# Grouped-query attention: two norms as one inside the phase, a batch at a time, and three rotated jobs in flight

**Trace summary.** How to read it: one execution, slowest core, us unless ns; L and a number is a source line. 1 busy time by engine, 2 the same in 40 slices (tenths; PEclk the granted TensorE clock), 3 DMA queues, 4 the chain that set the end, 5 groups by cost and what they waited for, 6 DMA issues and landing times. The chain is left out here.

```text
span 2730.2 us, 48785 instructions
## 1 busy us (share of the span) xinstructions
PE 2471.8 (91%) x14504; PEld 2067.4 (76%) x14504; DVE 1859.4 (68%) x4001; ACT 1503.1 (55%) x3727; POOL 1313.2 (48%) x1350
## 2 busy tenths in 40 slices
PE   5999999669999999789996999957999999969998
PEld 2788888558888888678885676746888888858887
DVE  5788888657777777645555555576777777745555
ACT  2566666357777776533332445445777777623333
POOL 2566666256757575223333333345666666513332
PEclk8999999789999999989998798978999999979999
DMA  1000000100000000023331000010000000013332
GB/s 34 14 9 13 9 13 7 45 6 27 28 5 28 5 15 1 13 89 109 108 108 45 1 1 1 0 42 20 24 18 15 19 15 3 1 50 111 111 109 83
DMA packets 100044, 92.47 MB, mean 34 GB/s; under 512 B 12018, under 2 KB 89122, under 8 KB 99876
## 3 DMA queue, kind: packets, MB, share of 16 engines
q1 hardware_dynamic: 99876, 90.45, 10.5%
HBM read 89.09 MB, written 1.32 MB: 33 GB/s over the span
## 5 line engine op out<-in xcount | busy, mean ns | idle before, releaser
L299 POOL TENSOR_TENSOR f0g_prob<-f0g_prob,f0g_rinv 128x128 f32<-128x128 f32 (+3 forms) x256 | 213.6, 834 | 184.1 <-DVE f0g_rinv L292 183.8
L299 POOL TENSOR_TENSOR f1g_prob<-f1g_prob,f1g_rinv 128x128 f32<-128x128 f32 (+3 forms) x256 | 213.7, 835 | 183.8 <-DVE f1g_rinv L292 183.5
L286 ACT ACTIVATE f1g_prob<-f1g_S,f1g_negmax 128x128 f32<-128x128 f32 (+3 forms) x256 | 135.9, 531 | 127.1 <-DVE f1g_negmax L276 126.1
L286 ACT ACTIVATE f0g_prob<-f0g_S,f0g_negmax 128x128 f32<-128x128 f32 (+3 forms) x256 | 135.9, 531 | 127.0 <-DVE f0g_negmax L276 126.0
L1623 POOL TENSOR_TENSOR f0e_scaled<-f0e_gate,f0e_weight 128x512 f32<-128x512 f32 x66 | 85.2, 1291 | 240.0 <-ACT f0e_gate L1610 237.1
L1623 POOL TENSOR_TENSOR f1e_scaled<-f1e_gate,f1e_weight 128x512 f32<-128x512 f32 x66 | 85.1, 1290 | 239.9 <-ACT f1e_gate L1610 237.0
L299 POOL TENSOR_TENSOR a_prob<-a_prob,a_rinv 128x512 f32<-128x512 f32 x128 | 133.1, 1040 | 132.2 <-DVE a_rinv L292 129.3
L326 DVE TENSOR_TENSOR f1g_pt_lo<-f1g_T,f1g_pt_hi 128x128 fp32r<-128x128 f32 (+3 forms) x256 | 123.4, 483 | 69.1 <-ACT f1g_pt_hi L320 69.0
L326 DVE TENSOR_TENSOR f0g_pt_lo<-f0g_T,f0g_pt_hi 128x128 fp32r<-128x128 f32 (+3 forms) x256 | 123.4, 482 | 69.2 <-ACT f0g_pt_hi L320 69.2
L299 POOL TENSOR_TENSOR b_prob<-b_prob,b_rinv 128x128 f32<-128x128 f32 (+3 forms) x128 | 91.7, 719 | 135.9 <-DVE b_rinv L292 135.8
L276 DVE TENSOR_REDUCE f0g_negmax<-f0g_S 128x1 f32<-128x128 f32 (+3 forms) x256 | 122.0, 477 | 10.1 <-PE f0g_S L271 10.0
(11 more groups left out here) (476 smaller groups left out, 9736.6 us busy)
## 6 DMA issues: line engine op xcount, KB each, us to landing
f0e_weight<-w_table SPq DMA_DIRECT2D x33, 512.0 KB, 3.6
f1e_weight<-w_table SPq DMA_DIRECT2D x33, 512.0 KB, 3.6
hT<-in_L_ffn_Wo SPq DMA_DIRECT2D x64, 128.0 KB, 2.0
f0g_wq_raw<-in_L_ffn_Wq SPq DMA_DIRECT2D x32, 128.0 KB, 2.3
f0m_raw<-in_L_ffn_Wg SPq DMA_DIRECT2D x32, 128.0 KB, 2.1
f0m_raw<-in_L_ffn_Wu SPq DMA_DIRECT2D x32, 128.0 KB, 2.2
f0m_raw<-in_L_ffn_Wd SPq DMA_DIRECT2D x32, 128.0 KB, 2.1
f1g_wq_raw<-in_L_ffn_Wq SPq DMA_DIRECT2D x32, 128.0 KB, 2.2
```

The costliest lines, as they stand in the source:

```text
L286: act.activation(self.prob_part(par, t, 0, self.used(t)), self.S[t % 2][:, 0:self.used(t)], ACT.Exp, bias=bias[:, n], accum_out=self.rowsu ...
L299: pool.tensor_tensor(part, part, self.rinv[:, n].broadcast_to([P, w]), ALU.mult).then_inc(self.normed.sem, 1)
```

**Timings so far.**

| | before |
|---|---|
| time, median of 3 runs | 2730.49 us (2728.94 to 2732.06) |
| the profiled execution | 2731.99 us, span 2730.2 us |
| mean granted TensorE clock | 0.944 |
| busy: TensorE, its weight loads | 2471.8 us (91%), 2067.4 us (76%) |
| busy: VectorE, ScalarE, GpSimd | 1859.4 us (68%), 1503.1 us (55%), 1313.2 us (48%) |

**Computes.**

```python
x = x + mla(layernorm(x))
x = x + ffn(layernorm(x))
x = x + mha(layernorm(x))
x = x + ffn(layernorm(x))

def layernorm(x): return (x - mean(x)) / sqrt(var(x) + 1e-5)
def rmsnorm(x, w): return w * (x * rsqrt(mean(x * x) + 1e-5))

def ffn(h):                          # h: (2, 512, 256), float32
    resid = h
    t = rmsnorm(h, ln1_w)
    q = rope((t @ Wq).reshape(B, S, 32, 128))
    k = rope((t @ Wk).reshape(B, S, 4, 128))     # each key head serves 8 query heads
    v = (t @ Wv).reshape(B, S, 4, 128)
    p = softmax(causal(q @ k.T / sqrt(128)))
    x = resid + (p @ v).reshape(B, S, 4096) @ Wo
    return x + experts(rmsnorm(x, ln2_w))        # 32 experts, 8 per token
```

**Change tried.** The two norm blocks ahead of the phase are gone. `GqaNorm` makes both norms in the phase itself from one set of statistics, with both roots in one activation, for one batch of four tiles and then the other; the normalised tile goes to `y` as scratch, and the residual itself is written by GpSimd later, in units 0 to 7. The high part of `hT` is made by ScalarE straight from the transposed bank with the weight as scale, the low part by VectorE. Loading and splitting of the first weights move into the phase, the key weight in two parts. A third pair of temporaries lets three rotated jobs be in flight, the low parts of rotated jobs alternate between VectorE and GpSimd, the order of the jobs is new, and query weights 4 to 7 are split during the list instead of in units 0 to 3. The first output weights are loaded only when the list is through. `flush` adds one accumulator at a time.

```diff
-GQA_START = [("k", 0, 0), ("q", 0), ("v", 0), ("v", 1), ("q", 1), ("v", 2), ("k", 0, 1), ("v", 3), ("q", 2), ("v", 4),
-             ("k", 1, 0), ("v", 5), ("k", 1, 1), ("v", 6), ("k", 2, 0), ("v", 7), ("s", 0), ("k", 2, 1), ("s", 1),
-             ("k", 3, 0), ("s", 2), ("k", 3, 1), ("s", 3)]
+GQA_START = [("k", 0, 0), ("q", 0), ("v", 0), ("q", 1), ("v", 1), ("n", 1), ("q", 2), ("v", 2), ("k", 1, 0), ("v", 3),
+             ("k", 0, 1), ("v", 4), ("k", 1, 1), ("v", 5), ("k", 2, 0), ("v", 6), ("s", 0), ("k", 2, 1), ("v", 7),
+             ("s", 1), ("k", 3, 0), ("s", 2), ("k", 3, 1), ("s", 3)]
+GQA_SLOTS = 3
...
+    def moments(self, dve, b):
         c = self.c
+        for t in range(QT * b, QT * b + QT):
+            dve.bn_stats(self.stats[:, t, :], c.x[:, t, :]).then_inc(self.stat.sem, 1)
+        for t in range(QT * b, QT * b + QT):
+            dve.wait_ge(self.stat.sem, self.stat.at(t + 1))
+            dve.bn_aggr(self.mv[:, t, :], self.stats[:, t, :]).then_inc(self.aggr.sem, 1)
+        dve.wait_ge(self.aggr.sem, self.aggr.at(QT * b + QT))
+        var = self.mv[:, QT * b:QT * b + QT, 1]
+        dve.tensor_scalar(self.sd[:, b, 0:QT], var, LN_EPS, None, ALU.add).then_inc(self.first.sem, 1)
+        dve.wait_ge(self.first.sem, self.first.at(b + 1))
+        dve.scalar_tensor_tensor(out=self.sd[:, b, QT:2 * QT], in0=self.sd[:, b, 0:QT], scalar=RMS_EPS, in1=var,
+                                 op0=ALU.mult, op1=ALU.add).then_inc(self.both.sem, 1)
+
+    def root(self, act, b):
+        act.wait_ge(self.both.sem, self.both.at(b + 1))
+        act.activation(self.sd[:, b, :], self.sd[:, b, :], ACT.Sqrt).then_inc(self.rooted.sem, 1)
+
+    def apply(self, dve, b):
+        c = self.c
+        dve.wait_ge(self.rooted.sem, self.rooted.at(b + 1))
+        dve.reciprocal(self.rstd[:, b, :], self.sd[:, b, :]).then_inc(self.inverted.sem, 1)
+        dve.wait_ge(self.inverted.sem, self.inverted.at(b + 1))
+        for t in range(QT):
+            dve.tensor_scalar(self.xn[:, QT * b + t, :], c.x[:, QT * b + t, :], self.mv[:, QT * b + t, 0:1],
+                              self.rstd[:, b, QT + t:QT + t + 1], ALU.subtract, ALU.mult).then_inc(self.normed.sem, 1)
+
+    def residual(self, pool, y, t):
+
+        b = t // QT
+        pool.wait_ge(self.inverted.sem, self.inverted.at(b + 1))
+        pool.tensor_scalar(y[:, t, :], self.c.x[:, t, :], self.mv[:, t, 0:1], self.rstd[:, b, t % QT:t % QT + 1],
+                           ALU.subtract, ALU.mult).then_inc(self.y_done.sem, 1)
+
+    def turn(self, pe, b):
+        pe.wait_ge(self.lo_done.sem, self.lo_done.at(KT * b))
+        for t in range(QT):
+            pe.wait_ge(self.normed.sem, self.normed.at(QT * b + t + 1))
+            for kt in range(KT):
+                ins = pe.transpose(self.banks[kt][:, t * P:(t + 1) * P], self.xn[:, QT * b + t, kt * P:(kt + 1) * P],
+                                   self.c.ident[:, :])
+        ins.then_inc(self.turned.sem, 1)
+
+    def hi(self, act, b):
+        act.wait_ge(self.turned.sem, self.turned.at(b + 1))
+        act.wait_ge(self.weighed.sem, self.weighed.at(16))
+        for kt in range(KT):
+            act.activation(self.part(self.c.hT_hi, b, kt), self.banks[kt][:, :], ACT.Copy, scale=self.wcol[:, kt:kt + 1]
+                           ).then_inc(self.hi_done.sem, 1)
+
+    def lo(self, dve, b):
+        for kt in range(KT):
+            dve.wait_ge(self.hi_done.sem, self.hi_done.at(KT * b + kt + 1))
+            dve.scalar_tensor_tensor(out=self.part(self.c.hT_lo, b, kt), in0=self.banks[kt][:, :],
+                                     scalar=self.wcol[:, kt:kt + 1], in1=self.part(self.c.hT_hi, b, kt).bitcast(F32),
+                                     op0=ALU.mult, op1=ALU.subtract).then_inc(self.lo_done.sem, 1)
...
-        temps = [(spare[:, 0, :], spare[:, 1, :]), (first.prob[1][:, 0:SEQ], first.prob[1][:, SEQ:2 * SEQ])]
+        temps = [(spare[:, 0, :], spare[:, 1, :]), (spare[:, 2, :], spare[:, 3, :]),
+                 (a.prob[1][:, 0:SEQ], a.prob[1][:, SEQ:2 * SEQ])]
...
-            return n - 2 if n < N_START else n - 1
+            if n < N_START:
+                return n - GQA_SLOTS
+            return n - 1 if n > N_START else (N_START - 1) // GQA_SLOTS * GQA_SLOTS
...
+        def on_pool(n):
+
+            return n < N_START and n % 2 == 1
...
-            if g == 0 and u < 4:
-                wq.append(4 + u)
...
             @block.scalar
             def _(act):
                 a.open(act, "act")
-                late = None
+                wk_hi_split(act, 0)
+                wq_hi_split(act, 0)
+                norm.root(act, 0)
+                wv_hi_split(act)
+                wq_hi_split(act, 1)
+                norm.hi(act, 0)
+                norm.root(act, 1)
+                wk_hi_split(act, 1)
+                wq_hi_split(act, 2)
+                rotated = []
                 for job in GQA_START:
-                    if job[0] == "v":
+                    if job[0] == "n":
+                        norm.hi(act, 1)
+                    elif job[0] == "v":
                         values_act(act, job[1])
                     elif job[0] == "s":
                         a.exp(act, 0, 0, job[1])
                     else:
                         rotate_swap(act, job)
-                        if late:
-                            rotate_hi(act, late)
-                        late = job
-                rotate_hi(act, late)
+                        if rotated:
+                            rotate_hi(act, rotated[-1])
+                        rotated.append(job)
+                        if len(rotated) in range(3, 8):
+                            wq_hi_split(act, len(rotated))
...
             @block.vector
             def _(dve):
                 a.open(dve, "dve")
+                norm.moments(dve, 0)
+                norm.apply(dve, 0)
+                norm.moments(dve, 1)
+                dve.wait_ge(norm.weighed.sem, norm.weighed.at(16))
+                norm.lo(dve, 0)
+                norm.apply(dve, 1)
                 a.clear_unseen(dve)
...
             @block.gpsimd
             def _(pool):
+                wk_lo_split(pool, 0)
+                wq_lo_split(pool, 0)
+                wv_lo_split(pool)
+                wk_lo_split(pool, 1)
+                wq_lo_split(pool, 1)
                 pool.wait_ge(tables.sem, tables.at(64))
...
                         rotate_sin(pool, job)
-                        if len(rotated) >= 1 and rotated[-1][0] == "k":
-                            rotate_lo(pool, rotated[-1])
+                        n = len(rotated) - 1
+                        if n >= 0 and on_pool(n):
+                            rotate_lo(pool, rotated[n])
                         rotated.append(job)
-                rotate_lo(pool, rotated[-1])
+                        if len(rotated) in range(1, 7):
+                            wq_lo_split(pool, len(rotated) + 1)
...
+                        if t == 2 and U < TILES:
+                            norm.residual(pool, y, U)
...
-            first = GqaFirst(c, attention, f"{name}g1")
-            norm_phase(c, f"{name}n1", c.x, False, dst=y, transpose=False, prefetch=first.load)
-            norm_phase(c, f"{name}n2", y, True, weight=column("L0_ffn_ln1_w"), beside=first)
-            gqa_phase(c, f"{name}g", y, first)
+        gqa_phase(c, f"{name}g", y)
```

More of the change, by code:

```diff
@@ L187, in _ @@
             def _(act):
-                if beside is not None:
-                    beside.split_hi(act)
                 act.wait_ge(shifted.sem, shifted.at(1))
@@ L205, in _, with __init__ @@
                     ins.then_inc(turned.sem, 1)
[L207 to L210, removed]
 class Attention:
-    def __init__(self, c, ctx, name, causal, shared=None):
-        self.c, self.causal, self.compact = c, causal, shared is not None
+    def __init__(self, c, ctx, name, causal, compact=False):
+        self.c, self.causal, self.compact = c, causal, compact
         sb = lambda n, s, dt=F32: c.sb(ctx, f"{name}_{n}", s, dt)
@@ L229, in __init__ @@
         self.O = c.ps(ctx, f"{name}_O")
[L230 to L235, removed]
+        self.prob = [sb(f"prob{n}", [P, PROB_COLS if compact else QT * SEQ]) for n in range(2)]
+        self.pt_hi = [sb(f"pt_hi{n}", [P, PT_COLS if compact else QT * SEQ], F32R) for n in range(2)]
+        self.pt_lo = [sb(f"pt_lo{n}", [P, PT_COLS if compact else QT * SEQ], F32R) for n in range(2)]
         self.step = PT_STEP if self.compact else SEQ
@@ L934, with __init__ @@
 GQA_ROTATED = [j for j in GQA_START if j[0] in "kq"]
 GQA_KEYS = [j for j in GQA_ROTATED if j[0] == "k"]
-class GqaFirst:
-    def __init__(self, c, ctx, name):
-        sb = lambda n, s, dt=F32: c.sb(ctx, f"{name}_{n}", s, dt)
+GQA_SLOTS = 3
+class GqaNorm:
+    def __init__(self, c, ctx, name, banks, xn):
+        sb = lambda n, s: c.sb(ctx, f"{name}_{n}", s)
         sem = lambda n: c.sem(ctx, f"{name}_{n}")
[L944 to L966, removed]
-        c = self.c
```

(180 more changed lines are left out.)

15 lines of the change are left out of this document (9 added, 6 removed).

**Estimate beforehand.** Projections were taken as bound first by TensorE, then by rotation with two temporary pairs. Gains of 13, 9 and 5 us make 27 a phase, 54 for both, nearly all on the path: 2677 us, range 2657 to 2700.

**Effect.** New time over old: 0.9847, so faster.

The changed kernel takes 2689.43 us (median of 4 runs, 2688.61 to 2690.82) against 2731.27 us before in the same series: 41.8 us less, a ratio of 0.9847 with a 95% interval of 0.983 to 0.9864. The profiled execution took 2690.82 us, its span is 2689.0 us.

The account below looks back on a forecast made before the run.

Parts of the forecast that it names:

- The norm term: Start of each grouped-query phase: one block boundary and second statistics gone, projections start after one batch; 13 us gained a phase.
- The list term: Projections before the unit loop: ten rotation periods in 31 us instead of 38, last low part off GpSimd; 9 us gained.
- Its step from engines that are not full: In the list's rotation, no engine is busy over 17.80 of 26 us, so two temporary pairs limit the jobs.
- the third pair: In the list, a third temporary pair lifts the slot limit: periods of 3.1 us, ten taking 31 us instead of 38.
- The other part of the term: In the list of projections, the last low part no longer queues on GpSimd; 2 us forecast.
- The unit term: First units: moving query-weight splits forward ends most of TensorE's 9.6 us wait, residual copies fit GpSimd's idle time; 5 us gained.
- The way to slower: GpSimd residual scalings of several us hold up eight units a phase, ScalarE's weight waits delay the norm; 2745 us, slower 3%.
- The second half: Of the way to slower: ScalarE's in-order waits for weights delay the norm; no size of its own given.

**Why the prediction was right, and where a term of it was wrong.**

The forecast was 2677 us (2657 to 2700), 54 us faster in three terms for each of the two phases: 13 from the norms, 9 from the list of projections, 5 from the first units. Measured were 2689.43 us, 41.8 us faster. That the range held is partly luck, for two errors ran against each other: over both phases the list came out 20.1 us worse than forecast and the norms 2.8 us worse, but the units 10.9 us better. With the units at their forecast the time would have been about 2700 us, the edge of the range.

**The main cause of the gain has two parts, nearly equal.** The norms now stand inside the phase, as one and a batch at a time: from the first statistics to the first projection matmul it is 11.55 and 12.17 us in the two phases instead of 23.38 and 23.58, 23.2 us together. And the splits of query weights 4 to 7 left the units: from the first matmul of the unit loop to the last score it is 530.0 and 529.6 us instead of 540.3 and 540.2, 20.9 us together. With those splits alone put back in the units the kernel took 2695.5 us and the units 540.0 and 541.4 us. With both batches normalised before the first projection it took 2700.5 us, and the start in f0 grew from 11.55 to 17.45 us: about half of that term is the overlap with the second batch. The other half, by difference, is one norm inside the phase instead of two blocks, together with the loading and splitting of the first weights that moved with it; these were not tested apart.

**The norm term was right, 13 forecast, 11.8 and 11.4 measured.** What was missed: the root stands behind two weight splits in ScalarE's order. The variances were ready at 518.18 us, but ScalarE took the first key weight at 518.17, the first query weight, when it had landed, at 519.61, then loaded a table for 1.28 us, and the root ran at 521.33. VectorE waited 3.39 us there, where the kernel before waited 0.27. In f1 it waited 2.86 us, but its four scalings behind that took 3.50 us beside GpSimd's low part of the value weight, against 1.38 in f0.

**The list term failed.** The list is the stretch from the first projection to the first matmul of the unit loop. The prediction said that a third pair of temporaries lifts the limit on jobs in flight, so that ten rotation periods take 31 us instead of 38, and that with the last low part off GpSimd 9 us are gained. The lists took 50.05 and 50.03 us against 49.21 and 48.81. Its step from engines that are not full (none over 17.80 of 26 us) to the pairs as the limit was half the truth. It set the weight splits, which it counted only as a gain in the units, at nothing in the list. GpSimd makes the low part of a weight between two sine products, ScalarE makes its high part behind the high part of the job just turned, and that needs the sine product before: sine, sum, high part, weight's high part, weight's low part, next sine, 4.26 us a round. With the weight's low part one job later, and nothing else changed, the sine products came 2.98 us apart, the list took 44.92 us and the kernel 2681.8 us. With two pairs instead of three the list grew by 3.65 us with this ring and by 4.00 without it: the third pair does count, for about half of the 7 us forecast, and the new order with its splits had eaten what it brings. The other part of the term, the last low part off GpSimd, gave 1.1 us of the 2 forecast: from the last cosine product to the unit loop it is 6.80 us instead of 7.93.

Even without the ring the list is 4.7 us over the 40.2 that the forecast implies (49.2 - 9). Two of the ten periods are long in the run with the weight's low part one job later: 5.3 us where the second batch's norm stands in VectorE's order (cosine products at 539.65 and 544.94) and 5.5 where the first score's exponential, behind a table load of 1.28 us, stands between two jobs (556.95 and 562.41). One mean period for all ten hid both.

**The unit term was half of what came: 5 forecast, 10.3 and 10.6 measured.** The forecast took about half of the 9.6 us that TensorE had waited for low parts (3.20, 2.23, 2.06 and 2.06 us). The gain says that all of it stood on the path. The units' pace, by the cosine products of the new queries, was 10.96, 11.06, 11.32, 10.38 and 9.07 us in the first units against 8.35 later, 11.0 us too much in all; in the changed kernel it is 8.89 and then 8.36 to 8.37, 0.6 too much. So 10.4 us went in these five units, 9.6 of them the waits themselves. Behind the first wait the granted clock was 0.50 over 4.9 us (the lower level, 1.2 GHz), behind the second 0.63 on average over 3.15 us; behind the third and the fourth it was full. Matmuls at a lower clock can so be a part of the remaining 0.8 us, which no run takes apart.

**The way to slower did not come.** The forecast feared residual scalings of several us each on GpSimd that hold up eight units, and a norm late behind ScalarE's waits for weights. The scalings take 1.22 to 1.23 us each, the units that hold them run, from the second on, at 8.36 to 8.37 us against 8.35 later, and TensorE waits for no low part of a weight there (0.0 us). The second half did come in small: it is the wait of 3.39 us above.

**What to carry to other kernels.**

When work is moved into the gaps of a pipeline that crosses engines, write down, for each in-order engine, what stands in front of what: a small split that GpSimd makes from ScalarE's result closed a ring round the whole rotation, and shifting it by one job gave 7.6 us without removing any work. Two engines that serve each other need the side work placed on the consumer at least one turn later than on the producer. And in a loop that TensorE limits, count its wait in full: here 9.6 us of waits had made the units 10.3 us longer.

**What the runs showed of the hardware that was not expected.**

GpSimd's scaling with two per-partition operands (128x256, float32) takes 1.22 to 1.23 us, while its subtraction of two such tiles takes 0.72 to 0.74 with VectorE out of the way; VectorE makes four of the same scalings in 1.38 us, but needed 3.50 for them in f1, where GpSimd's subtraction of two tiles of 128x1024 (2.34 us) ran beside them.

VectorE's sum of two SBUF tiles (128x512) takes 0.68 us alone and up to 1.77 when it starts beside a GpSimd operation. In the run with a query weight's low part one job later, one sum and GpSimd's low part of a query (timelines):

```profile
551.10 1.77 DVE L1131 TENSOR_TENSOR hT<-hT 128x512 f32<-128x512 f32 x1
```

```profile
551.03 1.29 POOL L1143 TENSOR_TENSOR f0g_q_lo<-hT,f0g_q_hi 128x512 fp32r<-128x512 f32 x1
```

The sum ended at 552.87 us, the low part at 552.32. GpSimd's low parts of query weights grew there in turn from 0.74 to between 1.18 and 1.20 us. The Trainium skill, "SBUF — State Buffer", section "SBUF: two separate sides", says that a VectorE instruction with two SBUF inputs and a GpSimd instruction that reads SBUF take one shared pair of ports as an exclusive lock, so that the later one waits for the whole of the other's instruction. The sum agrees with that: it ended 0.55 us after the low part, and alone it takes 0.68.
